# Perceiver block: attention sums stored per pair of heads and gathered as strips, instead of folded on TensorE

## What was changed

The fold, O, the normalising and the turning of the attention output are gone. oT of each pair is stored to DRAM (o_rows). For each of four groups of four pairs (two groups per batch), two transfers per head bring the sums back as strips in the layout in which the projection takes them, `strips[:, 0]`, and the denominators, repeated over the 16 partitions of their head, `strips[:, 1]`. VectorE adds up the four strips of each and takes reciprocals in four parts, for the first two groups between maxima 172 and 218, for the others after the last maximum; GpSimd multiplies. Rows without a kept key are made NaN through `empty`. exp has a seventh buffer (in xn); the scratch output of the maximum moves to xnT. ScalarE copies oT one exponential later. The loads of the first two down matrices and the first split of one (high_down) come later, and GpSimd's split of the second up matrix waits for xnT_split instead of xn_ready. The row products of turn_max alternate between the heads of a pair.

```diff
-PROBS = 6
+PROBS = 7
+HALF_PAIRS = PAIRS // (B * KIN)
+SUMS_AT = (172, 206)
+SCALES_AT = (164, 198, 240)
+SUM_PARTS = 4
+STORE_AT = {2 * pair + 6: (pair,) for pair in range(PAIRS - 3)}
+GATHER_AT = {21: (0, 1), 22: (2, 3), 25: (4, 5), 26: (6, 7), 30: (8, 9), 31: (10, 11)}
...
+            def store_o(pair):
+
+                sp.wait_ge(oT_ready, pair + 1)
+                sp.dma_start(o_rows[pair], oT[:]).then_inc(o_out, 16)
+
+            def gather_o(pair):
+
+                n = pair // HALF_PAIRS
+                sp.wait_ge(o_out, 16 * (pair + 1))
+                if n:
+                    sp.wait_ge(aT_ready, n)
+                else:
+                    sp.wait_ge(pv_done, STEPS // 2)
+                rows = o_rows[pair].rearrange("(k r) (s q) -> r k s q", k=4, s=2)
+                for side in range(2):
+                    at = (2 * (pair % HALF_PAIRS) + side) * D
+                    sp.dma_start(strips[at:at + D, 0], rows[0:D, :, side]).then_inc(strips_in, 16)
+                    sp.dma_start(strips[at:at + D, 1],
+                                 rows[D:D + 1, :, side].broadcast_to([D, 4, Q])).then_inc(strips_in, 16)
...
-                if 2 <= late < 4:
-                    load_down(late - 2, late - 2)
                 if late == 4:
                     for m, w in enumerate((sq, sk, sv)):
                         sp.dma_start(self_w[:, m], w).then_inc(self_in, 16)
+                for pair in STORE_AT.get(half, ()):
+                    store_o(pair)
+                for pair in GATHER_AT.get(half, ()):
+                    gather_o(pair)
+            store_o(PAIRS - 3)
+            gather_o(PAIRS - 4)
+            gather_o(PAIRS - 3)
+            for pair in range(PAIRS - 2, PAIRS):
+                store_o(pair)
+                gather_o(pair)
+            sp.wait_ge(aT_ready, B * KIN)
+            for e in range(2):
+                load_down(e, e)
...
+            def scale_sums(n):
+
+                pool.wait_ge(strips_summed, n + 1)
+                pool.tensor_tensor(aT[:, n, :], o_sum[:, 0, :], o_sum[:, 1, :], ALU.mult).then_inc(aT_ready, 1)
...
+                if g in SCALES_AT:
+                    scale_sums(SCALES_AT.index(g))
+            scale_sums(B * KIN - 1)
             rstds(1)
...
             low_weights(0, 0)
             rstds(2)
-            pool.wait_ge(xn_ready, 3 * T)
+            pool.wait_ge(xnT_split, T)
             low_weights(0, 1)
...
             def copy_oT(pair):
                 act.wait_ge(pv_done, PAIR_STEPS * (pair + 1))
+                if pair:
+                    act.wait_ge(o_out, 16 * pair)
                 act.activation(oT[:], ps_v[:, :], ACT.Copy).then_inc(oT_ready, 1)
-
-            def store_o(pair):
-
-                turn = TURN["fold", pair, 0]
-                act.wait_ge(ring_full, turn + 1)
-                act.activation(O[:, 2 * pair:2 * pair + 2, :, :].rearrange("p n t d -> p (n t d)"),
-                               ring[:, turn % RING, 0:4 * (D + 1)], ACT.Copy).then_inc(ring_done, 1)
...
-                    if c == 0 and done > 0 and done % PAIR_STEPS == 0:
+                    if c == 1 and done > 0 and done % PAIR_STEPS == 0:
                         copy_oT(done // PAIR_STEPS - 1)
...
             high_up(0, 0)
-            high_down(0, 0)
             copy_xnT(1)
...
+            high_down(0, 0)
             high_up(0, 1)
             high_down(0, 1)
...
+            def sum_strips(n, part):
+
+                if part == 0:
+                    dve.wait_ge(strips_in, 16 * 4 * HALF_PAIRS * (n + 1))
+                    if n:
+                        dve.wait_ge(aT_ready, n)
+                    mark(dve.tensor_reduce(o_sum[:, 1, :], strips[:, 1].rearrange("p k q -> p q k"), AX, ALU.add))
+                    return
+                dve.wait_ge(dve_own, count[0])
+                if part == SUM_PARTS - 1:
+                    dve.tensor_reduce(o_sum[:, 0, :], strips[:, 0].rearrange("p k q -> p q k"), AX,
+                                      ALU.add).then_inc(strips_summed, 1)
+                    return
+                to = o_sum[:, 1, (part - 1) * P:part * P]
+                mark(dve.reciprocal(to, to))
...
             for a in range(EARLY, STEPS):
                 maximum(a)
-            dve.wait_ge(max_ready, PAIRS)
-            normalise(0)
-            normalise(1)
-            tile_stats(0, T, add_attention)
+                if sum_due(a) is not None:
+                    n, part = sum_due(a)
+                    sum_strips(n, part)
+            find_empty()
+            for n in range(len(SUMS_AT), B * KIN):
+                for part in range(SUM_PARTS):
+                    sum_strips(n, part)
+                if n == len(SUMS_AT):
+                    tile_stats(0, T // 2, add_attention)
+            tile_stats(T // 2, T, add_attention)
             layer_norm(1)
...
-                for side in range(2):
-                    for t in range(2):
+                for t in range(2):
+                    for side in range(2):
                         at = GROUP_ROWS * side + MAX_ROW
...
-            def fold_o(pair):
-
-                pe.wait_ge(oT_ready, pair + 1)
-                bank = take_turn(("fold", pair, 0))
-                for k in range(4):
-                    ins = pe.matmul(bank[:, k * (D + 1):(k + 1) * (D + 1)], oT[:, k * P:(k + 1) * P], fold[:, 0:D + 1],
-                                    start=True, stop=True)
-                ins.then_inc(ring_full, 1)
...
-            turn_attn(0, T // 2)
-            fold_o(PAIRS - 1)
-
-            project_attn(0, T // 2)
-            turn_attn(T // 2, T)
-            project_attn(T // 2, T)
+            project_attn(0, T)
```

More of the change, by code:

```diff
@@ L108, in rows_due, with sum_due @@
     return pair if last == 0 and 0 <= pair < PAIRS else None
-def fold_due(step):
-    pair = step // PAIR_STEPS - 1
-    return pair if step % PAIR_STEPS == 1 and pair >= 0 else None
+def sum_due(a):
+    for n, first in enumerate(SUMS_AT):
+        part, off = divmod(a - first, 4)
+        if off == 0 and 0 <= part < SUM_PARTS:
+            return n, part
+    return None
 def ring_order():
@@ L122, in ring_order @@
             order.append(("rows", rows_due(s), 0))
-        if fold_due(s) is not None:
-            order.append(("fold", fold_due(s), 0))
         if 0 <= s + LEAD_B < STEPS:
             order += [("scores", s + LEAD_B, 0), ("scores", s + LEAD_B, 1)]
-    return order + [("fold", PAIRS - 1, 0)]
+    return order
 JOBS = ring_order()
@@ L135, in perceiver_block @@
     k_parts = nc.dram_tensor("k_parts", (PARTS, NH, D, S), F32, kind="Internal").ap()
+    o_rows = nc.dram_tensor("o_rows", (PAIRS, P, 2 * Q), F32, kind="Internal").ap()
     q_parts = nc.dram_tensor("q_parts", (PARTS, NH, D, Q), F32, kind="Internal").ap()
@@ L152, in perceiver_block @@
         w_o = sb("w_o", [P, KIN, E])
-        O = sb("O", [P, NH, Q // P, D + 1])
-        norm = sb("norm", [P, NH, Q // P])
-        any_kept = sb("any_kept", [P, NH, Q // P])
+        o_sum = sb("o_sum", [P, 2, Q])
+        empty = sb("empty", [P, Q // P])
         neg_max = sb("neg_max", [P, NH, Q // P])
@@ L160, in perceiver_block @@
         ident_bf = sb("ident_bf", [P, P], BF16)
-        fold = sb("fold", [P, 32])
         stats = sb("stats", [P, T, 6])
@@ L198, in perceiver_block @@
             kst_late = of_phase("kst_late", [P, HALVES - 1, HALF_KEYS], F32R)
-            probs = of_phase("probs", [P, PROBS, UT * Q])
+            probs_main = of_phase("probs_main", [P, PROBS - 1, UT * Q])
             kst_first = of_phase("kst_first", [P, HALF_KEYS], F32R)
@@ L203, in perceiver_block, with probs @@
             mask_int = of_phase("mask_int", [P, len(POOL_UNITS), UT, Q], I32)
+        def probs(g):
+            slot = g % PROBS
+            return probs_main[:, slot, :] if slot < PROBS - 1 else xn[:].rearrange("p t e -> p (t e)")
         def kst(half):
@@ L233, in perceiver_block @@
         oT = w_q[:].rearrange("p a n -> p (a n)")
-        unused = xn[:].bitcast(BF16).rearrange("p t e -> p (t e)")
+        unused = xnT[:].bitcast(BF16).rearrange("p a t -> p (a t)")
         up_sb = V_flat[:, 0:2 * KIN * 2 * F].rearrange("p (s a n) -> p s a n", s=2, a=KIN)
         down_sb = V_flat[:, 4096:4096 + 2 * FT * E].rearrange("p (s a n) -> p s a n", s=2, a=FT)
+        strips = V_flat[:, 4096:4096 + 2 * FT * E].rearrange("p (s k q) -> p s k q", s=2, k=4)
         self_w = V_flat[:, 6144:6144 + 3 * KIN * E].rearrange("p (w a n) -> p w a n", w=3, a=KIN)
@@ L244, in perceiver_block @@
         v2 = V_flat[:, at + 2048:at + 3072].rearrange("p (t e) -> p t e", t=T)
-        attn = V_flat[:, 7680:8704].rearrange("p (t e) -> p t e", t=T)
-        aT = V_flat[:, at + 4096:at + 5120].rearrange("p (t e) -> p t e", t=T)
+        aT = V_flat[:, 7680:8704].rearrange("p (n q) -> p n q", n=B * KIN)
         s2 = V_flat[:, at + 5120:at + 5632].rearrange("p (t k) -> p t k", t=T)
@@ L289, in perceiver_block @@
```

(67 more changed lines are left out.)

## The program it belongs to

```python
x = x + xattn(layernorm(x), ctx, ctx, wq, wk, wv, wo, mask)   # 256 queries, 4096 keys, masked softmax
x = x + self_attn(layernorm(x), Wq, bq, Wk, bk, Wv, bv)       # softmax in groups of 16 rows
x = x + ffn(layernorm(x), gate_w, gate_up_w, down_w)          # router softmax, top 2 of 8, silu(gate) * up
```

## Where the time went without the edit

| | |
|---|---|
| Time, median of 3 | 726.75 us (725.39 to 737.34) |
| Profiled execution: its own time, its span | 726.56 us, 724.8 us |
| Mean granted TensorE clock | 0.967 of full speed |
| Busy share of the span | PE 94%, VectorE 65%, ScalarE 60%, GpSimd 60% |
| Busy from 200 to 500 us, of 300 us | PE 300.0, VectorE 250.8, ScalarE 235.5, GpSimd 248.1 |

### One profiled run, no edit

The page is one execution under the profiler, slowest core; times in us unless marked ns, Lnnn a source line. Parts: engine busy times, 40 slices in busy tenths (PEclk is TensorE's granted clock), DMA queues, the critical chain, the costliest instruction groups (busy, mean ns, idle before and its releaser), DMA issues.

```text
span 724.8 us, 14624 instructions
## 1 busy us (share of the span) xinstructions
PE 678.2 (94%) x5836; PEld 446.2 (62%) x5836; DVE 469.7 (65%) x789; ACT 435.4 (60%) x786; POOL 431.6 (60%) x246
## 2 busy tenths in 40 slices
PE   5997999599999999999999999999969689999997
PEld 4896776355555555555555555555545568888887
DVE  5443466478888888888888888885033575555543
ACT  4664433267877777777877787777734244444431
POOL 4344451568878887888788888778731423333310
PEclk9999899779999999999999999999989699999999
DMA  8797974723544444454577653600002202222000
GB/s 304 249 344 194 290 219 158 139 44 67 73 69 70 79 66 79 60 87 58 84 172 121 125 90 50 94 2 1 2 0 88 87 6 87 85 85 87 0 0 30
DMA packets 29792, 71.41 MB, mean 99 GB/s; under 512 B 6433, under 2 KB 14114, under 8 KB 25506
## 3 DMA queue, kind: packets, MB, share of 16 engines
q1 hardware_dynamic: 29730, 70.55, 42.3%
HBM read 52.18 MB, written 18.35 MB: 97 GB/s over the span
## 4 chain that ended last, share of the span: by engine, by line
PE 78%; issue 8%; DVE 4%; ACT 3%; POOL 3%; DMA 2%; SPq 1%; ACTq 0%; POOLq 0%; DVEq 0%
PE ps_v L1113 19%; PE ring L1098 16%; PE ps_a L1057 10%; PE ring L1085 6%; PE ring L997 5%; PE ring L998 4%; PE ring L999 4%; PE ring L1123 2%; PE ps_a L997 2%; PE ps_a L998 2%; PE ps_a L999 2%; ACT up_high L682 2%; PE ps_v L997 2%; DVE V L960 1%; PE ps_v L999 1%
## 5 line engine op out<-in xcount | busy, mean ns | idle before, releaser
L824 DVE CUSTOM_DVE_ANT_0 xn<-ps_a,mask_bias 128x1024 bf16<-128x1024 f32 x256 | 313.3, 1224 | 95.4 <-PE ps_a L1057 92.3
L512 POOL TENSOR_TENSOR probs<-probs,mask_int 128x1024 int32<-128x1024 int32 x128 | 301.5, 2377 | 71.8 <-ACT probs L638 70.7
L638 ACT ACTIVATE probs<-ring 128x512 f32<-128x512 f32 x512 | 276.3, 596 | 73.3 <-PE ring L1098 60.1
L1113 PE MATMUL ps_v<-probs,V 128*17 128x256 f32 x2048 | 160.6, 387 | 1.1 <-POOL probs L512 1.1
L1057 PE MATMUL ps_a<-kst_late,qst 50*128 50x512 f32 x400 | 151.3, 459 | 0.0
L1098 PE MATMUL ring<-qst,kst_late 50*128 50x256 f32 x800 | 148.2, 305 | 0.0
L1098 PEld LDWEIGHTS ring<-qst,kst_late 50*128 50x128 f32 x800 | 106.9, 185 | 63.5 <-ACT probs L638 35.1
L458 POOL TENSOR_TENSOR ctx_low<-ctx_raw,ctx_high 128x1024 fp32r<-128x1024 f32 x14 | 33.9, 2420 | 56.2 <-ACT ctx_high L572 56.1
L1057 PEld LDWEIGHTS ps_a<-kst_late,qst 50*128 50x128 f32 x400 | 61.7, 190 | 4.2 <-DVE unit_max L824 2.1
L997 PE MATMUL ps_a<-xnT_high,up_high 128*128 128x512 f32 x128 | 51.9, 405 | 10.5 <-DVE V L960 8.4
L548 POOL TENSOR_TENSOR down_low<-V,down_high 128x1024 fp32r<-128x1024 f32 x8 | 19.3, 2416 | 67.3 <-ACT down_high L690 67.3
(11 more groups left out here) (178 smaller groups left out, 1020.8 us busy)
## 6 DMA issues: line engine op xcount, KB each, us to landing
kst_late<-k_parts SPq DMA_DIRECT2D x150, 128.0 KB, 4.7
k_parts<-kp_main SPq DMA_DIRECT2D x20, 512.0 KB, 4.1
ctx_raw<-ctx_in SPq DMA_DIRECT2D x16, 512.0 KB, 5.3
V<-up_w SPq DMA_DIRECT2D x8, 1024.0 KB, 4.9
k_parts<-kp_odd SPq DMA_DIRECT2D x12, 512.0 KB, 4.2
kst_first<-k_parts SPq DMA_DIRECT2D x42, 128.0 KB, 4.4
V<-down_w SPq DMA_DIRECT2D x8, 512.0 KB, 3.9
qst<-q_parts SPq DMA_DIRECT2D x96, 16.0 KB, 4.3
```

The lines of the kernel that those rows point to most:

```text
L512: pool.tensor_tensor(tile.bitcast(I32), tile.bitcast(I32), keep, ALU.mult).then_inc(pool_masked, 1)
L638: act.activation(probs[:, g % PROBS, c * 512:(c + 1) * 512], ring[:, TURN["scores", g, c] % RING, :], ACT.Exp).then_inc(ring_done, 1)
L824: dve.tensor_tensor_reduce(unused[:, a % 2 * 1024:(a % 2 + 1) * 1024], ps_a[:, a % 2, :], mask_bias[:, t, keys * 1024:(keys + 1) * 1024], ...
L1113: ins = pe.matmul(ps_v[32 * k:32 * k + D + 1, side * Q:(side + 1) * Q], V[:, n, u * UT + k, :], probs[:, g % PROBS, k * Q:(k + 1) * Q], st ...
```

## Measured

Change in run time: +2.2%.

The changed kernel takes 743.25 us (median; 735.37 to 745.94) beside 726.87 us for the kernel before: a ratio of 1.0221, 95% interval 1.0188 to 1.0254, so it is slower, by 1.9 to 2.5%. The profiled execution took 743.63 us with a span of 741.8 us (before: 726.56 and 724.8), at a mean granted TensorE clock of 0.942 (before 0.967).

What follows compares the result with a forecast made beforehand. TensorE was taken to set the pace from about 175 to 523 us; 726.7 - 15 + 9 + 7 - 3 = 724.7, put at 722.5 us for rows and clock, with a range of 712 to 731.

Steps and rivals of the forecast that it cites:

- The fold returns 15 us: Loop over pairs: fifteen of sixteen folds, each holding TensorE for 1.06 us, go; about 15 us returned.
- the reordered row products and the later copy: Loop over pairs: the row products may return 1 to 2 us; ScalarE's copy, one exponential later, may cost as much.
- Stalls in the loop, 9 us: Loop over pairs: TensorE waits about 5 us at the first sum, 3 at the second, 1 elsewhere; 9 us back.
- The reason given for the delay: Loop: gathers of pairs 2 and 3 queue on SyncE behind pair 8's store; issuing and landing then take some 7 us.
- The eight operations: Loop: VectorE, busy 1224 ns of a step of about 1.4 us, gets eight more operations on tiles of similar size.
- The clock: Whole kernel: with the rows, may give a little more, taking the forecast from 724.7 to 722.5 us.
- The tail, 7 us more: End of attention: store, gather, four VectorE operations, GpSimd product and two projections take about 15.5 us instead of 8.5.
- The experts' start, 3 us less: Before the experts: GpSimd's up_low starts after the low parts of xnT; 2 to 4 us less, say 3.
- The way to slower: Gathers land after 5 us or more, both sums stall TensorE by 10 us, tail 10 us longer: about 738 us; slower 0.05.

## Review

### Why the prediction was wrong

The main cause of the slowdown is a wait for data: in the loop over pairs of heads, VectorE came to the sums of the first two groups 8.4 and 3.3 us before their strips (the stored sums of the pairs, gathered back from DRAM) had landed, the maxima stood behind the sums in VectorE's program, TensorE ran out of score buffers (9.1 and 3.7 us idle) and then went on at half clock. With those sums ten maxima later and nothing else moved but GpSimd's products behind them, the kernel took 721.32 us instead of 743.25; with the gathers of the last two pairs of each of these groups issued half a pair earlier and the sums in place, 722.44 us. So the waits with their consequences cost about 21 us, more than the whole slowdown.

Point by point:

- **The fold returns 15 us: right.** A pair took 23.83 us before and 22.85 after where nothing waits; over fifteen pairs this is 14.8 us. What the reordered row products and the later copy add to it no run takes apart.
- **Stalls in the loop, 9 us: the step that failed.** The forecast was that TensorE would wait 5 us at the first sum, 3 at the second, 1 elsewhere. The pairs of the two sums took 17.7 and 7.0 us over the usual 22.85, and the next one 0.7: 25.4 us. The way of it was foreseen (strips late, VectorE in order, TensorE out of buffers); the size was off by 16 us. Of the 25.4 us, 12.8 are TensorE's two idle times (forecast 8), 8.8 are steps at half clock behind them (forecast nothing), and 3.8 are left, close to the 3.2 that VectorE's eight operations cost with the sums ten maxima later. The three reasons:
  - The strips came later than estimated. They were to take some 7 us from the pair's end; VectorE's sum began 10.5 us after the copy of the pair's sums did (356.70 to 367.17). With the two 1 MB loads of up matrices behind the gathers in the queue, 3.1 us of the wait went: the one ahead of these gathers was overlooked. The reason given for the delay, the store that waits for the running pair, explains little of it: with the gathers ahead of the store the wait fell by 1.0 us only, since SyncE was issuing key, query and up loads until the pair ended.
  - The eight operations were taken to be on tiles of about a maximum's size (1.22 us), and at the end of attention priced at about 1.1 us each. The two reductions over strips take 1.9 to 2.0 us each, the reciprocals 0.95. The first reduction and a maximum come between the landing of the strips and the next free score buffer, so TensorE idled 9.1 us for a wait of 8.4. The Trainium skill, "SBUF — State Buffer", section "Door 1: The DMA port swizzle", says that accesses which go to a new 16-byte line each time pay a penalty; these reductions step 1 KB from element to element, and 1.88 us beside the 1.22 us of a maximum over as many columns fits it, but that is another operation on another buffer, and no run here changed the layout.
  - The clock was left out as a cost in the loop; the forecast even hoped for a little from it. After idling 9.1 us TensorE showed a granted clock of 0.50 (1.2 GHz) for 17 us. Six steps took 15.09 us (371.40 to 386.49) where four with a mask and two without take 8.70 at full clock (1.56 and 1.23 us each): 6.4 us on top of the idle time. Behind the second wait three steps took 6.45 us in place of 4.02. With the first sum four maxima later TensorE idled 5.1 us less, but the pair was 11.4 us shorter. The Trainium skill, "TensorE: Matmul & The Clock Gate", section "HAM oscillation — how this bites in real kernels", describes work that starts slow behind a wait for a transfer, which these steps show; it prices the low clock at half of the time spent in it, an estimate of 7.5 us for these six steps, and the measured 6.4 us decide.
- **The tail, 7 us more: nearly right, in part by luck.** From the last copy of sums to the last residual add took 16.75 us against 8.49, 8.3 us more (15.5 against 8.5 forecast). Copy and store took 2.7 us and not 3.5; the four VectorE operations took 5.9 us and not 4.4, and GpSimd's product and the projections 4.3 us: four products of the projection took 2.08 us at a granted clock of 0.50, where eight had taken 1.99 at full clock.
- **The experts' start, 3 us less: right in kind, half the size.** The four low parts of xnT, which had taken 7.35 us beside GpSimd's split, took 0.42 to 0.43 us each, and the first expert product began as the gate products ended, 2.2 us gained on the gate's start; with what came before it, 1.5 us are left.
- **The way to slower** that was named, late gathers with both sums stalling TensorE by 10 us and a tail 10 us longer, is near to what happened, with other sizes: idle times of 9.1 and 3.7 us, gathers that landed in 3.8 us (median) and not 5, a tail 8.3 us longer, and the half clock, which it did not name; 743.25 us and not 738. It was given a chance of 0.05.

Summed with the measured terms: -14.8 + 25.4 + 8.3 - 1.5 - 0.3 - 0.1 = 17.0 us, the difference of the two spans (741.8 - 724.8).

What the change is worth without the waits is small: at 721.32 us, 0.6% below the kernel before (0.3 to 1.0%), because 11.6 of the 14.8 us of the fold are given back by the eight operations in the loop (3.2 us) and by the tail (8.4 us in that run's trace, 16.91 from the last copy to the last add). Why TensorE stayed at half clock for 17 us after the first wait and for 7 after the second, though it was busy in the records both times, is open; no run here tests it.

### What to carry to other kernels

Work that is moved onto an engine that another one waits for must find its data there: add up when the transfers are issued (the issuing queue's own time, what it has issued ahead, the bytes ahead), and put the work where the slack is, or issue half a stage earlier; here either one was worth 21 us. Price a stall of TensorE at more than its idle time: here 5.1 us of idle time went with 11.4 us of the pair. And a change that saves 1 us a pair in the middle may give much of it back in a serial tail of store, gather and sum at the end: here 8.3 of 14.8 us.

### What was not expected of the hardware

- TensorE at 1.2 GHz for 17 us while busy in the records (5.00 of 5.00 us, granted clock 0.50), after 9.1 us of idle time; after 3.7 us of idle time it was about 7 us. With the gathers ahead of the store, TensorE went on after 2.7 us of idle time at a granted clock of 0.99 for 1.7 us, and only then fell to 0.50 for some 3 us, busy throughout.
- A store of 256 KB landed in 2.0 us (median of 16), half the 3.9 us of the 512 KB loads, but in 5.1 us where the loads of keys and of an up matrix were under way.
- A strided reduction of 1024 elements on VectorE took 1.88 to 2.02 us, against 1.22 us for the maximum over 1024 columns.
